# A windowed-attention and block-attention kernel on eight cores: the first core of each sequence starts 96 columns later in its buffers, and two branches work on the needed columns only

## The chip, the cores and the metric

The kernel runs on the 8 cores of one Trainium2 chip, each core by itself, without talk between them. The metric is device microseconds of the slowest core. The kernel before takes 154.06 us (median of 3 runs, 153.99 to 154.13).

## What is computed

Four sequences of 1024 tokens, 128 features each. A layer norm is taken once; two branches read its result `xn`:

```
xn = layernorm(x)
s  = block_attention(xn)        # 16 heads of 8, causal inside blocks of 32 tokens, rotary, then Wout
f  = xn
for l in range(2):              # two layers
    h = shift_token(f)          # the upper 64 features come from the token before
    q, k, v = split(h @ wqkv[l])
    q, k = l2norm(q) * q_scale, l2norm(k) * k_scale    # 8 heads of 64, then rotary with xpos
    f = f + local_attention(q, k, v) @ wo[l]           # windows of 64: own window and the one before
    h = layernorm(shift_token(f)) * lg + lb
    a, g = split(h @ w1[l] + b1[l])                    # 341 hidden
    f = f + (a * gelu(g)) @ w2[l] + b2[l]
out = x + s * silu(f)
```

## The kernel before

Two cores share a sequence. Each works on 640 columns (tokens lie along the free dimension, features on the 128 partitions): the even core on tokens 0 to 639, of which it keeps 516, the odd core on tokens 384 to 1023, of which it keeps the last 508. The 132 columns in common are a halo: a window and a shifted token back, for each of two layers. The 640 columns are 5 tiles of 128 for attention, and three chunks (`CHUNKS`: 256, 256 and 128 columns) for the norm, the projections of the block branch and the feed-forward.

The work is cut into steps with a name and a number. `PE_STEPS`, `ACT_STEPS`, `DVE_STEPS` and `POOL_STEPS` (L119 to L183) list the order of the steps on each engine, and the `B_...` tables above them say which of the 8 banks of the matmul output memory each step writes. An engine takes its list strictly in order; a step waits on semaphores for its inputs, and a matmul step waits in `take` (L430) until the last readers of its bank are done. The names of the steps, by stage:

- Norm, per chunk: `n_centre` (TensorE, L467), `n_square` (ScalarE), `n_variance` (TensorE), `n_logarithm` and `n_inverse` (ScalarE), `n_scale` (VectorE, L899, writes X), `n_shift` (ScalarE), `input_high` and `input_low` (VectorE, L966 and L971), which split the shifted input into two fp32r parts for the projections. `warm` steps are matmuls on a constant whose result nothing reads.
- Layers, per tile i (0 to 9, five in each layer): `q_project`, `k_project`, `v_project` (TensorE, three fp32r matmuls of 512 columns each), squares, `q_sum`/`k_sum` and `q_multiply`/`k_multiply` (VectorE, two 512-column operations each), adds and scales on GpSimd, `q_turn`/`k_turn` (transposes), `scores`, `maxima` and `subtract` (VectorE, two of each per tile), `p_turn` (transposes, two per tile), `exps`, `values`, `normalise`, `o_turn`, `output`, `x_add`.
- Feed-forward, per chunk f (0 to 5): `f_centre` 1 matmul, `f_variance` 1, `f_ups` three steps of two, `f_down` 3, so 11 matmuls; on VectorE `f_scale`, three `f_hidden`, `f_add`; on ScalarE squares, logarithms and `f_gate`.
- Block branch: `a_project` (four per chunk), `a_multiply` (VectorE, L908), `a_rotate` and `a_expand` (GpSimd); per tile t `a_scores` (4 mask matmuls and 16 products of 32 by 32 operands), `a_values` (16), `a_turn` (4), `a_output` (16), `a_out_turn`, `a_out_project`, and on VectorE `a_maxima`, `a_subtract`, `a_spread`, `a_normalise`.
- End: `gate_tanh`, `gate_product`, `gate`, and a store per chunk.

Each fp32 matmul stands in the profile as two matmul instructions. Line L443 is the helper that issues every matmul, L452 the one for transposes, so tiles are told apart by the names of their operands. All loads are issued by SyncE at the start, in the order of the code.

Of the kernel before, what the change touches and what calls it, by code (L numbers as in the profile page):

```python
# [98 lines left out]
B_Y = (4, 0, 5, 7, 6, 0, 1, 5, 6, 0)

B_FSTAT = (0, 2, 3, 1, 6, 0)
B_FUP = (0, 5, 0, 2, 3, 4, 1, 2, 6, 5, 3, 0, 5, 7, 0, 1, 5, 7)
B_FY = (6, 5, 5, 3, 0, 1)
B_FBIAS = (4, 5)
# [3 lines left out]
    n_centre:0 warm:0 warm:1 warm:2 n_variance:0 warm:3 warm:4 warm:5 warm:6 warm:7 warm:8 warm:9 warm:10 warm:11  # L108
    warm:12 warm:13 warm:14 warm:15 q_project:0 n_centre:1 q_project:1 n_centre:2 k_project:0 k_project:1
    a_project:0 n_variance:1 n_variance:2 a_project:1 a_project:2 a_project:3 a_project:4 a_project:5 a_project:6  # L110
    a_project:7 v_project:0 v_project:1 a_project:8 q_project:2 q_project:3 k_project:2 k_project:3 a_project:9
    q_turn:0 q_turn:1 f_bias:0 f_bias:1 q_project:4 k_turn:0 a_project:10 a_project:11 k_project:4 v_project:2
    v_project:3 k_turn:1 scores:0 k_turn:2 scores:1 q_turn:2 q_turn:3 p_turn:0 p_turn:1 scores:2 values:0 k_turn:3
    p_turn:2 p_turn:3 o_turn:0 scores:3 output:0 values:1 p_turn:4 p_turn:5 q_turn:4 o_turn:1 values:2 k_turn:4
    output:1 a_scores:0 p_turn:6 p_turn:7 o_turn:2 scores:4 f_centre:0 v_project:4 f_variance:0 values:3 output:2
    f_ups:0 f_ups:1 o_turn:3 f_ups:2 a_scores:1 output:3 f_down:0 a_turn:0 a_turn:1 p_turn:8 p_turn:9 f_centre:1
    a_scores:2 k_project:5 k_project:6 q_project:5 f_variance:1 values:4 a_values:0 a_values:1 q_project:6 f_ups:3
    f_ups:4 f_ups:5 a_values:2 a_output:0 o_turn:4 k_turn:5 q_turn:5 output:4 f_down:1 a_turn:2 f_centre:2
    scores:5 a_output:1 v_project:5 f_variance:2 q_project:7 k_project:7 q_project:8 k_turn:6 q_turn:6 a_values:3  # L119
    f_ups:6 f_ups:7 f_ups:8 scores:6 k_project:8 p_turn:10 p_turn:11 f_down:2 v_project:6 values:5 v_project:7  # L120
    q_project:9 a_out_turn:0 p_turn:12 p_turn:13 o_turn:5 k_project:9 q_turn:7 values:6 k_turn:7 v_project:8
    output:5 a_output:2 o_turn:6 scores:7 output:6 a_out_turn:1 v_project:9 q_turn:8 f_centre:3 a_values:4
    f_variance:3 k_turn:8 p_turn:14 k_turn:9 p_turn:15 q_turn:9 scores:8 scores:9 f_ups:9 f_ups:10 f_ups:11
    values:7 p_turn:16 p_turn:17 f_down:3 o_turn:7 values:8 p_turn:18 p_turn:19 output:7 o_turn:8 values:9
    a_scores:3 output:8 o_turn:9 a_out_turn:2 a_out_project:0 f_centre:4 output:9 a_scores:4 f_variance:4
    f_centre:5 a_out_project:1 a_turn:3 f_variance:5 a_out_project:2 a_turn:4 f_ups:12 a_output:3 a_output:4
    f_ups:13 f_ups:14 f_ups:15 f_ups:16 f_ups:17 f_down:4 a_out_turn:3 a_out_turn:4 f_down:5 a_out_project:3
    a_out_project:4
# [1120 lines left out]
```

## Time and profile before

| | |
|---|---|
| median of 3 runs | 154.06 us |
| profiled execution: its own time | 154.22 us |
| profiled execution: span of the slowest core (core 5) | 152.4 us |
| spans of the 8 cores | 149.3 to 152.4 us |
| busy on core 5: TensorE, VectorE, ScalarE, GpSimd | 140.4, 122.4, 92.8, 62.5 us |

The profile is of one execution. Its page lists busy time per engine, the busy tenths in 40 slices with the clock granted to TensorE, and groups of instructions with the idle time ahead of them and what ended it. A busy engine is one with an instruction in flight. The lower of TensorE's two levels, 1.2 GHz, shows as a granted clock of 0.50, the upper, 2.4 GHz, as 1.00.

### The profile page before, as it was taken

The numbers are of one execution on the slowest core, as the hardware profiler recorded it, in microseconds if no ns is written. First come the engines' busy times: TensorE is split into PE (matmuls) and PEld (weight loads), VectorE is DVE, ScalarE is ACT, GpSimd is POOL, SyncE is SP. The second block draws the span as 40 slices with busy tenths as digits, with TensorE's granted clock in tenths as the row PEclk, the third lists the DMA queues.
The fourth block names the chain that finished last, engine by engine and source line by source line (L and its number), as shares of the span: only waits on it lengthen the run. The fifth ranks groups of instructions, "written<-read, shape, count | busy, mean of one in ns | idle before, by whom it ended". The sixth has DMA issues, their size and how long they took to land.

```text
span 152.4 us, 4815 instructions; the slowest of 8 cores (149.3 to 152.4 us)
## 1 busy us (share of the span) xinstructions
PE 140.4 (92%) x1809; PEld 116.4 (76%) x1809; DVE 122.4 (80%) x256; ACT 92.8 (61%) x201; POOL 62.5 (41%) x67
## 2 busy tenths in 40 slices
PE   0799799989999999999999989999999999999980
PEld 0798578867888887877788876888988888887860
DVE  3238999988689899767999999999986797466684
ACT  3263868744589344685756855968636964437940
POOL 0059589958693941020466080604787000000000
PEclk9999999955999999999999999999999999999997
DMA  5999965100103100002000003004131000000011
GB/s 70 242 292 322 302 216 127 38 2 15 24 0 74 37 4 0 4 16 54 6 4 0 0 4 76 0 0 113 31 68 43 4 0 4 0 0 4 6 34 52
DMA packets 5734, 8.74 MB, mean 57 GB/s; under 512 B 656, under 2 KB 2832, under 8 KB 5712
## 3 DMA queue, kind: packets, MB, share of 16 engines
q1 hardware_dynamic: 5712, 8.44, 20.6%
q8 instruction: 15, 0.25, 0.7%
q14 instruction: 7, 0.06, 0.1%
HBM read 5.58 MB, written 0.33 MB: 39 GB/s over the span
## 4 chain that ended last, share of the span: by engine, by line
PE 71%; DVE 4%; issue 2%; ACT 1%; DVEq 0%
PE ps L443 54%; PE ps L452 17%; DVE lsplit L966 1%; DVE R L1067 1%; DVE smax L1010 0%; DVE ksin L1002 0%; DVE prob L1019 0%; DVE A_OUT L1081 0%; DVE kcos L1004 0%; ACT A_OUT L762 0%; DVE R L1041 0%; DVE x_in L1083 0%; ACT tanh L859 0%; DVE A_OUT L1076 0%; DVEq L331 0%
## 5 line engine op out<-in xcount | busy, mean ns | idle before, releaser
L443 PE MATMUL ps<-wqkv,lsplit 128*128 128x512 f32 x90 | 27.9, 441 | 0.7 <-DVE lsplit L971 0.5
L443 PEld LDWEIGHTS ps<-wqkv,lsplit 128*128 128x128 f32 x90 | 16.9, 203 | 5.1 <-issue 1.4
L1157 POOL TENSOR_TENSOR kr<-kcos,ksin 128x512 f32<-128x512 f32 x10 | 13.2, 1317 | 14.8 <-DVE kcos L1004 13.2
L1150 POOL TENSOR_TENSOR qr<-qr,rnorm 128x512 f32<-128x512 f32 x10 | 10.6, 1062 | 10.0 <-ACT rnorm L791 9.9
L443 PE MATMUL ps<-fx,w 128*128 128x256 f32 (+3 forms) x72 | 14.7, 350 | 0.0
L1010 DVE TENSOR_REDUCE smax<-ps 128x4 f32<-128x512 f32 x20 | 12.8, 683 | 2.3 <-PE ps L443 2.2
L822 ACT ACTIVATE pT<-ps 128x512 f32<-128x512 f32 x20 | 11.0, 600 | 5.5 <-PE ps L452 5.5
L1145 POOL TENSOR_TENSOR qr<-qcos,qsin 128x512 f32<-128x512 f32 x10 | 12.8, 1278 | 3.5 <-DVE qcos L983 2.9
L698 ACT ACT_TABLE_LOAD x10 | 12.8, 1283 | 0.9 <-PEq L1241 0.7
L1019 DVE TENSOR_TENSOR prob<-ps,smax 128x512 f32<-128x512 f32 x20 | 12.8, 680 | 0.0
L443 PEld LDWEIGHTS ps<-fx,w 128*128 128x128 f32 (+1 forms) x72 | 10.9, 178 | 2.3 <-issue 0.6
L1136 POOL TENSOR_TENSOR kexp<-kR,const 128x512 f32<-128x512 f32 x5 | 5.4, 1091 | 16.1 <-PE ps L443 16.1
L443 PEld LDWEIGHTS ps<-VB,pT 128*64 128x64 f32 x160 | 10.1, 137 | 2.4 <-issue 2.2
L443 PE MATMUL ps<-V,pT 128*64 128x65 f32 x160 | 11.5, 224 | 0.0
L443 PE MATMUL ps<-VB,pT 128*64 128x65 f32 x160 | 11.5, 224 | 0.0
L443 PE MATMUL ps<-oT,wo 128*128 128x128 f32 x80 | 11.2, 282 | 0.0
L827 ACT ACTIVATE oT<-ps 128x512 f32<-128x512 f32 x10 | 6.0, 597 | 8.4 <-PE ps L452 8.4
L1162 POOL TENSOR_TENSOR kr<-kr,rnorm 128x512 f32<-128x512 f32 x10 | 10.5, 1050 | 1.3 <-ACT rnorm L791 1.1
L452 PE MATMUL ps<-const,prob 128*128 128x128 f32 x80 | 10.9, 276 | 0.0
L443 PEld LDWEIGHTS ps<-oT,wo 128*128 128x128 f32 x80 | 9.8, 191 | 1.2 <-issue 0.7
L443 PE MATMUL ps<-kT,qT 64*64 64x128 f32 x320 | 10.5, 269 | 0.0
L443 PEld LDWEIGHTS ps<-V,pT 128*64 128x64 f32 x160 | 10.1, 137 | 0.0
(117 smaller groups left out, 334.5 us busy)
## 6 DMA issues: line engine op xcount, KB each, us to landing
VB<-V SPq DMA_DIRECT2D x19, 130.0 KB, 2.4
wqkv_in<-in_wqkv SPq DMA_DIRECT2D x6, 256.0 KB, 7.0
w_in<-in_w SPq DMA_DIRECT2D x1, 682.0 KB, 9.9
ltab<-in_ltab SPq DMA_DIRECT2D x2, 320.0 KB, 6.7
arot<-in_arot SPq DMA_DIRECT2D x1, 640.0 KB, 9.3
wo<-in_wo SPq DMA_DIRECT2D x1, 512.0 KB, 13.3
awt<-in_awt SPq DMA_DIRECT2D x1, 384.0 KB, 8.4
w<-in_w SPq DMA_DIRECT2D x1, 384.0 KB, 13.8
```

The source lines that it names most:

```text
L443: return nc.tensor.matmul(out_, l, r, start=start, stop=stop, skip_group_check=True)
L452: return nc.tensor.matmul(out_, in_, ident, is_transpose=True, start=True, stop=True, skip_group_check=True)
L698: act.add_instruction(mybir.InstLoadActFuncSet(name=nc.get_next_instruction_name(), engine=mybir.EngineType.Activation, act_func_set_id=wh ...
L822: nc.scalar.activation(pT[:, grp, :], ps[:, B_PT[n], :], ACT.Exp).then_inc(l_exp[grp], 1)
L827: nc.scalar.activation(oT[:], ps[:, B_OT[i], :], ACT.Copy).then_inc(l_oT, 1)
L1010: v.tensor_reduce(smax[:, i % 2, PAIRS * grp:PAIRS * (grp + 1)], ps[:, B_S[2 * i + grp], :].rearrange("p (s k) -> p s k", s=PAIRS), AX_X, ...
L1019: v.tensor_tensor(prob[:, i % 2, grp, :].rearrange("p (s k) -> p s k", s=PAIRS), ps[:, B_S[2 * i + grp], :].rearrange("p (s k) -> p s k", ...
L1136: g.tensor_tensor(kexp[:, t % 2, :].rearrange("p (b h k) -> p b h k", b=BLKS, h=INGRP), tile(kR, t).rearrange("p (b k) -> p b k", b=BLKS). ...
L1145: g.tensor_tensor(qr[:, i % 2, :], qcos[:], qsin[:], ALU.add).then_inc(l_qadd, 1)
L1150: g.tensor_tensor(hd(qr[:, i % 2, :]), hd(qr[:, i % 2, :]), rnorm[:, i % 2, 0:HEADS].unsqueeze(2).broadcast_to([P, HEADS, HD]), ALU.mult). ...
L1157: g.tensor_tensor(kr[:, i % 2, :], kcos[:], ksin[:], ALU.add).then_inc(l_kadd, 1)
L1162: g.tensor_tensor(hd(kr[:, i % 2, :]), hd(kr[:, i % 2, :]), rnorm[:, i % 2, HEADS:2 * HEADS].unsqueeze(2).broadcast_to([P, HEADS, HD]), AL ...
```

## The change

The even core's 640 columns now hold tokens -96 to 543 (`LEAD` = 96, the first 96 are zeros), of which columns 96 to 611 are kept; the odd core's columns are as before. With that, columns 0 to 63 are no longer needed after the first layer's attention on either core, and columns 0 to 95 no longer at the output. The parts:

- The input chunks are 128, 256, 256 columns (`ICHUNKS`) and no longer 256, 256, 128. Tile 0 alone hangs on the first chunk; tile 1 now hangs on the second.
- The feed-forward's first chunk is columns 64 to 255 (192 columns) in layer 0 and 96 to 255 (160) in layer 1 (`FCHUNKS`). The gate and the stores follow layer 1.
- The block branch starts at column 96 (`ACHUNKS`): its first projections have 32 columns, and its tile 0 one block of 32 instead of four. That tile's `a_scores` has one mask matmul and four products, `a_values` 4 matmuls, `a_turn` 1 and `a_output` 4.
- Local attention has three masks and no longer two, by a wider load and one more copy on ScalarE.
- `keep_or_clear` multiplies half a column by 1 or 0, twice: behind `x_add` of layer 1's tile 0 and behind the first `f_add`.
- Thirteen `warm` steps instead of sixteen, and new orders and banks throughout.

```diff
+LEAD = 96
-CHUNKS = [(t, min(CW, TOKENS - t)) for t in range(0, TOKENS, CW)]
+ICHUNKS = [(0, P), (P, CW), (P + CW, CW)]
+WHOLE = [(t, min(CW, TOKENS - t)) for t in range(0, TOKENS, CW)]
+ACHUNKS = [(LEAD, P - LEAD)] + ICHUNKS[1:]
+FCHUNKS = [[(max(t, first), t + w - max(t, first)) for t, w in WHOLE] for first in (WIN, LEAD)]
...
+        def input_chunk(t):
+            return (t + 1) // TPC
+        def a_blocks(t):
+            return range(BLKS) if t else range(LEAD // ABLK, BLKS)
+        def split_chunk(n):
+            return (WHOLE if n // NCH else ICHUNKS)[n % NCH]
...
             def a_scores(t):
-                for g in range(GROUPS):
-                    take(B_ASCORE[t] + g, (a_sub, t + 1))
-                for g in range(GROUPS):
-                    mm(ps[:, B_ASCORE[t] + g, 0:P], ident_bf[:], amask[:], True, False)
+                banks = [B_ASCORE[t] + g for g in range(GROUPS)] if t else [B_ASCORE[t]]
+                for bank in banks:
+                    take(bank, (a_sub, t + 1))
+                for bank in banks:
+                    mm(ps[:, bank, 0:P], ident_bf[:], amask[:], True, False)
+                if t == 0:
+                    for g in range(GROUPS):
+                        last = mm(ps[32 * g:32 * g + 32, banks[0], 0:P], qA[32 * g:32 * g + 32, LEAD:P],
+                                  kexp[32 * g:32 * g + 32, par, 0:P], False, True)
...
             def f_centre(f):
-                start, w = CHUNKS[c]
+                start, w = FCHUNKS[L][c]
...
             def masks(_):
-                for kind in range(2):
+                for kind in range(3):
...
+            def keep_or_clear(last, r, count):
+                last.then_inc(lead_in, 1)
+                dve.wait_ge(lead_in, count)
+                return v.tensor_scalar(r[64:P, LEAD:LEAD + 1], r[64:P, LEAD:LEAD + 1], keep[64:P], None, ALU.mult)
...
-        start = (core % 2) * LATER
-        mine = {**arrays, **shape_constants(start), "xT": con(x[core // 2, start:start + TOKENS].T)}
+        start = LATER if core % 2 else -LEAD
+        mine = {**arrays, **shape_constants(start), "xT": con(np.pad(x[core // 2], ((LEAD, 0), (0, 0)))[LEAD + start:LEAD + start + TOKENS].T)}
...
-    own = (slice(0, SPLIT_AT), slice(HALO, TOKENS))
+    own = (slice(LEAD, LEAD + SPLIT_AT), slice(HALO, TOKENS))
```

What the new orders do is shown at three places. First VectorE, from the first norm's product X to the last operation of `k_multiply:0` (kcos); rot is `a_multiply`, wqkv `wqkv_low`, nt the sums. Before:

```order
L899 TENSOR_TENSOR X<-sq,ps 128x256
L966 CAST lsplit<-R 128x256
L971 TENSOR_TENSOR lsplit<-R,lsplit 128x256
L913 TENSOR_TENSOR wqkv<-wqkv_in,wqkv 128x512
L988 TENSOR_REDUCE nt<-sq 128x8
L981 TENSOR_TENSOR qsin<-ps,lrot 128x512
L983 TENSOR_TENSOR qcos<-ps,lrot 128x512
L988 TENSOR_REDUCE nt<-sq 128x8
L993 TENSOR_REDUCE nt<-sq 128x8
L1002 TENSOR_TENSOR ksin<-ps,lrot 128x512
L1004 TENSOR_TENSOR kcos<-ps,lrot 128x512
```

and of the change:

```order
L929 TENSOR_TENSOR X<-sq,ps 128x128
L1003 CAST lsplit<-R 128x128
L1008 TENSOR_TENSOR lsplit<-R,lsplit 128x128
L943 TENSOR_TENSOR wqkv<-wqkv_in,wqkv 128x512 x2
L1025 TENSOR_REDUCE nt<-sq 128x8
L1030 TENSOR_REDUCE nt<-sq 128x8
L1018 TENSOR_TENSOR qsin<-ps,lrot 128x512
L1020 TENSOR_TENSOR qcos<-ps,lrot 128x512
L1039 TENSOR_TENSOR ksin<-ps,lrot 128x512
L1041 TENSOR_TENSOR kcos<-ps,lrot 128x512
```

The first chunk's three operations (X and the two halves of lsplit) have half the columns; the weight split `wqkv_low:0`, which stood ahead of them, now stands behind them, and `q_sum:1` is gone from this stretch.

Second TensorE, from `q_project:0` (wqkv,lsplit) through the first projections of the block branch (X,awt). Before:

```order
L443 MATMUL ps<-wqkv,lsplit 128x512 x3
L443 MATMUL ps<-x_in,centre_w 128x256
L443 MATMUL ps<-wqkv,lsplit 128x512 x3
L443 MATMUL ps<-x_in,centre_w 128x128
L443 MATMUL ps<-wqkv,lsplit 128x512 x6
L443 MATMUL ps<-X,awt 128x256
L443 MATMUL ps<-sq,mean_w 128x256
L443 MATMUL ps<-sq,mean_w 128x128
L443 MATMUL ps<-X,awt 128x256 x7
L443 MATMUL ps<-wqkv,lsplit 128x512 x6
```

and of the change:

```order
L462 MATMUL ps<-wqkv,lsplit 128x512 x6
L462 MATMUL ps<-mean_w 128x128
L462 MATMUL ps<-x_in,centre_w 128x256 x2
L462 MATMUL ps<-sq,mean_w 128x256 x2
L462 MATMUL ps<-X,awt 128x32 x4
L462 MATMUL ps<-awt,X 32x128 x4
L462 MATMUL ps<-X,awt 128x256 x4
L462 MATMUL ps<-wqkv,lsplit 128x512 x9
L462 MATMUL ps<-X,awt 128x256 x2
```

Only tile 0 is projected ahead of the norm of the other chunks, and `a_values:0` (awt,X, now 4 matmuls) stands here; before it came in the middle of the kernel, behind `f_variance:1`.

Third VectorE, up to the first `maxima` (smax) and `subtract` (prob). Before:

```order
L988 TENSOR_REDUCE nt<-sq 128x8
L993 TENSOR_REDUCE nt<-sq 128x8
L1002 TENSOR_TENSOR ksin<-ps,lrot 128x512
L1004 TENSOR_TENSOR kcos<-ps,lrot 128x512
L981 TENSOR_TENSOR qsin<-ps,lrot 128x512
L983 TENSOR_TENSOR qcos<-ps,lrot 128x512
L1010 TENSOR_REDUCE smax<-ps 128x4 x2
L1019 TENSOR_TENSOR prob<-ps,smax 128x512 x2
```

and of the change:

```order
L952 TENSOR_TENSOR bias<-ps,vecs 128x2x2
L953 TENSOR_TENSOR bias<-ps,vecs 85x2
L1030 TENSOR_REDUCE nt<-sq 128x8
L1018 TENSOR_TENSOR qsin<-ps,lrot 128x512
L1020 TENSOR_TENSOR qcos<-ps,lrot 128x512
L1039 TENSOR_TENSOR ksin<-ps,lrot 128x512
L1041 TENSOR_TENSOR kcos<-ps,lrot 128x512
L1047 TENSOR_REDUCE smax<-ps 128x4
L1030 TENSOR_REDUCE nt<-sq 128x8
L1047 TENSOR_REDUCE smax<-ps 128x4
L1056 TENSOR_TENSOR prob<-ps,smax 128x512 x2
L1018 TENSOR_TENSOR qsin<-ps,lrot 128x512
```

`q_multiply:4` (qsin, qcos) is gone from ahead of the maxima; it stands behind the two `subtract` now, and `k_sum:4` stands between the maxima.

## Rows read from the trace of the kernel before

**Rows 1.** Page, part 1: busy us (share of the span) xinstructions.

```profile
PE 140.4 (92%) x1809; PEld 116.4 (76%) x1809; DVE 122.4 (80%) x256; ACT 92.8 (61%) x201; POOL 62.5 (41%) x67
```

**Rows 2.** Stretches, core 5: length; PE, PEld, DVE, ACT, POOL busy; granted clock; DMA.

```profile
42.90:60.00 17.10, 16.87 (x310) 14.51 (x309) 15.79 (x31) 10.38 (x22) 9.94 (x12) 1.00 0.11 26
60.00:75.00 15.00, 15.00 (x175) 11.52 (x173) 11.02 (x24) 9.91 (x17) 2.08 (x2) 1.00 0.09 20
75.00:110.00 35.00, 34.28 (x511) 28.50 (x514) 33.52 (x66) 24.94 (x54) 16.39 (x15) 1.00 0.11 25
110.00:148.20 38.20, 37.99 (x583) 31.68 (x583) 27.90 (x64) 22.73 (x51) 6.60 (x6) 1.00 0.07 16
```

**Rows 3.** Timeline, core 5: first maxima and first p_turn; start us, us, engine.

```profile
39.29 1.29 DVE L1010 TENSOR_REDUCE smax<-ps 128x4 f32<-128x512 f32 x2 [1.78 <-PE ps L443]
...
41.89 1.04 PE L452 MATMUL ps<-const,prob 128*128 128x128 f32 x8
```

**Rows 4.** Timeline, core 0: the same two pieces.

```profile
36.20 1.29 DVE L1010 TENSOR_REDUCE smax<-ps 128x4 f32<-128x512 f32 x2
...
38.80 1.04 PE L452 MATMUL ps<-const,prob 128*128 128x128 f32 x8
```

**Rows 5.** Stretches, core 5, where the clock is low.

```profile
30.90:38.00 7.10, 6.40 (x25) 5.29 (x29) 6.18 (x15) 2.93 (x8) 4.87 (x5) 0.53 0.02 6
```

**Rows 6.** Timeline, core 5: from the first chunk's arrival to the first projection.

```profile
4.68 1.19 PE L443 MATMUL ps<-x_in,centre_w 128*128 128x256 f32 x2 [4.68 <-DMA x_in<-in_xT]
...
5.91 0.39 ACT L706 ACTIVATE sq<-ps 128x256 f32<-128x256 f32 x1 [3.88 <-PE ps L443]
...
6.15 0.56 SPq L400 DMA_DIRECT2D arot<-in_arot  x1
...
6.94 1.06 PE L443 MATMUL ps<-sq,mean_w 128*128 128x256 f32 x2
...
9.06 0.42 DVE L899 TENSOR_TENSOR X<-sq,ps 128x256 f32<-128x256 f32 x1 [1.53 <-ACT sq L717]
...
11.12 0.85 DVE L971 TENSOR_TENSOR lsplit<-R,lsplit 128x256 fp32r<-128x256 f32 x1
...
12.12 0.93 PE L443 MATMUL ps<-wqkv,lsplit 128*128 128x512 f32 x3
```

**Rows 7.** Timeline, core 5: VectorE's pieces up to the first maxima.

```profile
17.34 0.68 DVE L1004 TENSOR_TENSOR kcos<-ps,lrot 128x512 f32<-128x512 f32 x1
...
19.39 1.08 DVE L908 TENSOR_TENSOR rot<-ps,arot 128x256 f32<-128x256 f32 x3
...
20.98 0.47 DVE L966 CAST lsplit<-R 128x256 fp32r<-128x256 f32 x1
...
28.50 1.17 DVE L971 TENSOR_TENSOR lsplit<-R,lsplit 128x128 fp32r<-128x128 f32 x1
...
36.83 0.68 DVE L983 TENSOR_TENSOR qcos<-ps,lrot 128x512 f32<-128x512 f32 x1
```

**Rows 8.** DMA issues: out<-in engine op xcount, KB each, us to landing.

```profile
arot<-in_arot SPq DMA_DIRECT2D x1, 640.0 KB, 9.3
```

**Rows 9.** Groups by form, TensorE: out<-in (tiles, moving operand) xcount | busy us, mean ns.

```profile
L443 PE MATMUL ps<-fx,w 128*128 128x256 f32 x32 | 8.1, 389 | 0.0
...
L443 PE MATMUL ps<-awt,X 128*32 128x128 f32 x160 | 5.2, 275 | 0.0
...
L452 PE MATMUL ps<-const,pA 128*128 128x128 f32 x20 | 2.8, 272 | 0.0
...
L443 PE MATMUL ps<-kexp,qA 32*32 32x128 f32 x160 | 2.5, 280 | 0.0
...
L443 PE MATMUL ps<-fx,w 128*128 128x128 f32 x16 | 2.2, 281 | 0.0
L443 PE MATMUL ps<-vexp,pTA 128*32 128x36 f32 x160 | 2.2, 201 | 0.0
L443 PE MATMUL ps<-amask,ident_bf 128*128 128x128 bf16 x20 | 1.9, 219 | 0.0
```

More of the change, by code:

```diff
@@ L99 @@
[L99 to L104, printed above, removed]
-PE_STEPS = """
[L108 to L128, printed above, removed]
@@ L170 @@
-    f_scale:4 f_scale:5 gate_product:0 a_normalise:3 a_normalise:4 f_hidden:12 f_hidden:13 f_hidden:14 f_hidden:15
-    gate:0 f_hidden:16 f_hidden:17 f_add:4 f_add:5 gate_product:1 gate_product:2 gate:1 gate:2
+    zeros:0 constants:0 n_scale:0 input_high:0 input_low:0 wqkv_low:0 wqkv_low:1 q_sum:0 k_sum:0 q_multiply:0
+    k_multiply:0 n_scale:1 wqkv_low:2 a_multiply:0 a_multiply:1 a_multiply:2 n_scale:2 input_high:1 a_multiply:3
+    input_low:1 a_multiply:4 a_multiply:5 a_multiply:6 a_multiply:7 input_high:2 a_spread:0 q_multiply:1 q_sum:1
@@ new lines @@
+    input_low:2 k_sum:1 k_multiply:1 f_bias_add:0 q_sum:2 a_multiply:8 a_multiply:9 q_multiply:2 q_sum:3 k_sum:2
+    k_multiply:2 a_multiply:10 a_multiply:11 f_bias_add:1 k_sum:3 q_multiply:3 k_multiply:3 maxima:0 k_sum:4
+    maxima:1 subtract:0 subtract:1 q_multiply:4 maxima:2 maxima:3 subtract:2 subtract:3 a_spread:1 q_sum:4
+    normalise:0 maxima:4 maxima:5 k_multiply:4 maxima:6 maxima:7 subtract:4 subtract:5 normalise:1 subtract:6
+    subtract:7 a_maxima:0 a_subtract:0 x_add:0 wqkv_low:3 wqkv_low:4 x_add:1 normalise:2 normalise:3 f_scale:0
@@ new lines @@
+    maxima:8 maxima:9 subtract:8 subtract:9 f_hidden:0 f_hidden:1 f_hidden:2 a_maxima:1 x_add:2 x_add:3
+    a_subtract:1 f_add:0 input_high:3 input_low:3 a_normalise:0 a_maxima:2 wqkv_low:5 f_scale:1 a_subtract:2
+    k_sum:5 q_sum:5 k_multiply:5 q_multiply:5 normalise:4 k_sum:6 q_sum:6 f_hidden:3 q_multiply:6 f_hidden:4
+    f_hidden:5 k_multiply:6 x_add:4 maxima:10 maxima:11 subtract:10 f_add:1 input_high:4 input_low:4 subtract:11
+    a_normalise:1 f_scale:2 a_spread:2 a_spread:3 k_multiply:7 q_multiply:7 k_sum:7 f_hidden:6 f_hidden:7
@@ new lines @@
+    f_hidden:8 maxima:12 q_sum:7 maxima:13 f_add:2 input_high:5 subtract:12 input_low:5 subtract:13 k_sum:8
+    q_sum:8 k_multiply:8 q_multiply:8 normalise:5 q_sum:9 q_multiply:9 normalise:6 k_sum:9 k_multiply:9 maxima:14
+    maxima:15 subtract:14 a_normalise:2 x_add:5 x_add:6 subtract:15 maxima:16 maxima:17 subtract:16 subtract:17
+    f_scale:3 maxima:18 maxima:19 subtract:18 subtract:19 normalise:7 normalise:8 x_add:7 f_hidden:9 f_hidden:10
+    f_hidden:11 a_spread:4 normalise:9 a_maxima:3 a_subtract:3 x_add:8 a_maxima:4 a_subtract:4 x_add:9 f_scale:4
@@ L463, in n_centre @@
             def n_centre(c):
-                w = CHUNKS[c][1]
+                w = ICHUNKS[c][1]
                 pe.wait_ge(centre_made, 1)
```

331 lines of the change are left out of this document (179 added, 152 removed).

## The prediction

> **What bounds the kernel now.** I read first the page's busy times, then the stretches of core 5, the slowest, then the timelines of the places where the two engines hand over. TensorE is busy for 140.4 us of a span of 152.4 [rows 1]. The stretches show where that is the bound: from 42.9 to 60, 60 to 75, 75 to 110 and 110 to 148.2 TensorE is busy for 16.87, 15.00, 34.28 and 37.99 us, that is 104.1 of 105.3 [rows 2]. In these stretches a matmul less is time less, as long as the others follow. VectorE is the one that may not: it has 33.52 us of work in the 35 from 75 to 110, but only 11.02 in the 15 from 60 to 75 [rows 2].
>
> Ahead of 42.9 it is the other way round. The first `p_turn` starts at 41.89 on core 5 and at 38.80 on core 0, in both 2.60 us after the first `maxima` [rows 3, 4]. On core 0 that `maxima` starts without any wait of VectorE; on core 5 VectorE had waited 1.78 us for TensorE, whose clock was granted at 0.53 from 30.9 to 38, so nearly all of that time at 1.2 GHz [rows 3 to 5]. From the end of `k_multiply:0` at 18.02 to the end of `q_multiply:4` at 37.51 VectorE runs without a wait: 19.5 us of its own work [rows 7]. So the time splits in two: up to the first `p_turn` VectorE's queue decides, with the clock as a disturbance, and from there to the last matmul it is TensorE's work.
>
> The sum is made against the profiled execution, 154.22 us with a span of 152.4; the median of the runs, 154.06, lies 0.16 lower.
>
> **Part 1: TensorE's work behind the first `p_turn`.** Ahead of `p_turn:0` both lists hold the same steps, except that `a_values:0` has moved there. What is left behind it shrinks by these:
>
> - Feed-forward of the first chunk, 11 matmuls, so 22 instructions. 256 columns take 8.1/32 = 0.253 us, 128 columns 2.2/16 = 0.138 [rows 9], so 0.90 ns a column. Layer 0 loses 64 columns: 22 x 64 x 0.90 = 1.27 us. Layer 1 loses 96: 1.90 us.
> - `a_values:0`: 5.2/5 = 1.04 us a tile [rows 9]. It is quartered, and moved to the front, where TensorE has holes: all 1.04 go.
> - `a_scores:0`: mask matmuls 1.9/20 = 0.095 each, three fewer, 0.29; products 2.5/5 = 0.50 a tile, to a quarter, 0.37 [rows 9].
> - `a_turn:0`: three of four transposes at 2.8/20 = 0.14, so 0.42 [rows 9]. `a_output:0`: 2.2/5 = 0.44 to a quarter, 0.33 [rows 9]. Its last turn and projection at 32 columns: 96 x 2 x 0.90 ns = 0.17, say 0.2.
>
> Together 5.8 us. Not all of it can be cashed. What falls away before 75 us (layer 0's feed-forward, scores and turn of tile 0, 2.35 us) lies where VectorE has 4 us of holes. What falls away from 75 to 110, `a_values:0`, `a_output:0` and the last pieces of tile 0, is 1.57 us in a stretch where VectorE is busy for 96%. VectorE gets some relief there too, as tile 0's spread, maxima and subtract shrink, but it has `q_multiply:4` (1.2 us) to catch up behind the first `subtract`. I put the loss at 1.5; its ends are 0 and 3.9, which is all that TensorE saves ahead of 110. Layer 1's 1.90 lies behind 110, where VectorE has 27.90 of 38.2 [rows 2], and counts in full.
>
> The two `keep_or_clear` wait for the operation just ahead on their own engine. None such is in the trace; they cost at least nothing and at most two of the 0.47 us of a 256-column cast [rows 7], though they have one column; I take 0.2 in all.
>
> **Part 2: the front.** On core 5 the first x chunk is there at 4.68, and its split ends at 11.12 + 0.85 = 11.97, 7.3 us later [rows 6]. Of that, `n_variance:0` stands 0.64 behind three warm matmuls (square done at 6.30, matmul at 6.94 [rows 6]); the new order has it ahead of them. The rest, 6.65 us, is operations whose columns halve. For matmuls half the columns take 0.138 instead of 0.253 [rows 9]; ScalarE and VectorE have more fixed cost. The gain is at least 0.64 and at most 0.64 + 3.3; I take a third of the rest, so 2.9. The weight split, which was hidden before, now stands behind and takes 0.5 of it back: the first projection starts near 9.7, not 12.12, 2.4 earlier. The three warm matmuls that go filled a wait and cost nothing.
>
> `k_multiply:0` then ends at 18.02 - 2.4 - 0.6 (`q_sum:1` now comes later) = 15.0. Next but two is `a_multiply:0`, which needs the table arot: issued at 6.15, landed 9.3 later, 15.45 [rows 6, 8]. VectorE reaches it near 16.0, so it fits with half a microsecond to spare; a later landing would go on one for one, since `n_scale:2` and `input_high:1`, and through them `q_project:1` and all of tile 1, are queued behind this wait. From there to the first `maxima` the 19.5 us lose `q_multiply:4` (1.2), get `q_sum:1` (0.6), lose 4 x 96 columns of `a_multiply` (three of 256 take 1.08 [rows 7]: 0.5) and get 0.3 for the wider norm of the last chunk and the moved, quartered `a_spread:0`: 18.7. Maxima at 33.7, first `p_turn` 2.6 later, at 36.3, if TensorE is ready. On the slowest core it wasn't, by 1.8 us, and I leave that wait in: 38.1 against 41.9, a gain of 3.8. The ends are 5.6, without the wait, and 0, if what delays the front now delays it to the same moment.
>
> Within this, the split of x is the least certain piece. A 256-column cast took 0.47 us, yet a 128-column subtraction 1.17 while GpSimd was working [rows 7]. All four late splits now have 256 columns; I leave their sum as it is, near 3 us. Were each held to 1.2, it would be 4.8, the front's gain 2.0 and the time 148 us. The Trainium skill, SBUF — State Buffer, section "Who interferes with whom", says that a VectorE operation which uses both read ports and a GpSimd operation lock each other out for a whole instruction. By that rule, which the two rows agree with, the outcome hangs on where the new GpSimd order puts its operations, and the slow figure would be drawn more often as the front gets denser.
>
> The third mask is one more 512-column copy on ScalarE, which is busy for 61% [rows 1], in a queue that waits for VectorE there; its 64 KB come behind arot in the load queue. If that cover were gone it would cost about 0.6 us, once. The tail after the last matmul, 4.2 us of span, keeps its steps. On VectorE the feed-forward and gate lose columns too, without being waited for.
>
> **Sum:** 154.22 - 3.8 (front) - 5.8 (matmuls) + 1.5 (not cashed) + 0.2 (clears) = 146.3, and 0.16 off for the median: **146.1 us**. Its own range is 144 to 148.
>
> **The rivals.**
>
> - *VectorE paces the whole middle.* For it speaks the 33.52 of 35 us [rows 2]; against it the 4 us of holes just ahead. All 3.9 us of matmuls ahead of 110 are lost instead of 1.5: 148.5 us.
> - *The front does not move.* If tile 1, which now waits for the second chunk's whole norm, or the low clock holds the first `p_turn` at the old 41.9, the 3.8 are lost: 149.9 us. For it speaks that TensorE's wait on core 5 came from the clock and not from its queue [rows 3, 5]; against it that core 0, without such a wait, shows VectorE's work alone as the bound [rows 4].
> - *The clock stays low: slower than before.* On core 5 the granted clock was 0.53 for 7.1 us, after a front in which TensorE kept waiting [rows 5]. The new front gives TensorE less to do and drops three warm matmuls. Each microsecond of low clock where TensorE is the bound costs half a microsecond of work. The 8 us of gain are gone once 16 us more of it lie behind the first `p_turn`; with 20 us more the time is 156.1. Against it: the clock was at 1.00 in all four stretches from 42.9 on [rows 2], since there TensorE is never idle for long. The Trainium skill, TensorE: Matmul & The Clock Gate, section "HAM oscillation — how this bites in real kernels", tells that matmul work in short bursts between waits can lose the clock again and again, each time at a cost. The trace shows one such fall per core, not several.
> - *Better.* TensorE is ready at 36.3 and every matmul saved counts: 154.06 - 5.6 - 5.8 + 0.2 = 142.9.
> - *It doesn't do what it says.* The new order shows the narrow forms on every engine, so only a balance of gains and waits would give the old time.
>
> **How the numbers follow.** The forecast, 0.60; VectorE in the middle, 0.16; the front stays, 0.12; better, 0.05; low clock, 0.05; the old time, 0.02. All but the last two are faster: 0.93. The range goes from 142.9 to 150.2: the front's case has to be in, as 0.12, 0.05 and 0.02 left out together with part of the better case would be over 2 in 10. Within 0.2% (0.3 us, about what a measurement of this kernel can tell from no change) 0.02, slower 0.05.
>
> **What would show it.** Right: first `maxima` at 33 to 36 us and first `p_turn` at 36 to 39 on all cores; from there to the last matmul about 102 us instead of 106; matmul forms of 192 and 160 columns at about 0.20 and 0.17 us an instruction; TensorE's waits from 75 to 110 in place of 0.7 now at 1 to 2.5 us, for VectorE. Wrong: a first `p_turn` after 40, waits of TensorE over 4 us behind it, or a clock below 1.00 in any stretch behind it.

## The result, and the profile after

The change takes the kernel from 154.03 to 149.11 us (medians of four runs each; ratio 0.9686, 95% interval 0.9656 to 0.9715). The forecast was 146.1 us with a range of 142.9 to 150.2; the time lies in the upper part of that, outside the forecast's own 144 to 148 and near the rival called "the front does not move" (149.9). Of about 8 us forecast 4.9 came. Two later executions, one of e7 (162.36 us) and one of the kernel before (169.49), show cores of one die at a granted clock of 0.81 to 0.83 and are left out of the ratios and of e7's time.

The profiled execution of the changed kernel took 149.28 us, span 147.5 on core 5, again the slowest. Its page, busy times and, by engine, the chain of work that ended last, beside [rows 1]:

```profile
PE 134.8 (91%) x1725; PEld 112.6 (76%) x1725; DVE 118.7 (80%) x258; ACT 92.5 (63%) x202; POOL 61.7 (42%) x67
...
PE 62%; DVE 18%; issue 9%; ACT 5%; DMA 2%; DVEq 1%; SPq 0%; ACTq 0%
```

TensorE has 5.6 us less to do and is busy for nearly the same share (91%, before 92%). The stretches of core 5 from the first `p_turn` (41.37) to the end of the last matmul, with the same columns as [rows 2], the last row over all of it:

```profile
41.37:60.00 18.63, 18.62 (x323) 16.17 (x321) 16.40 (x33) 11.70 (x24) 9.45 (x10) 1.00 0.17 38
60.00:75.00 15.00, 14.76 (x212) 12.09 (x211) 12.96 (x30) 9.57 (x19) 0.00 (x0) 1.00 0.01 3
75.00:110.00 35.00, 34.37 (x461) 28.32 (x459) 33.00 (x66) 25.93 (x57) 23.11 (x21) 1.00 0.15 33
110.00:143.40 33.40, 32.69 (x500) 28.03 (x499) 23.45 (x60) 20.22 (x46) 1.74 (x2) 1.00 0.03 9
41.37:143.42 102.05, 100.45 (x1491) 84.62 (x1489) 85.83 (x185) 67.42 (x143) 34.30 (x32) 1.00 0.09 21
```

Behind the first `p_turn` the time came out as forecast: 102.05 us where the kernel before took 106.1, with the clock at 1.00 throughout. Ahead of it, it did not. The front of core 5, TensorE's timeline from the first x chunk to tile 1's projections (start us, us, engine; in brackets its wait and who ended it), beside [rows 6]:

```profile
4.93 0.77 PE L462 MATMUL ps<-x_in,centre_w 128*128 128x128 f32 x2 [4.93 <-DMA x_in<-in_xT]
6.07 0.79 PE L462 MATMUL ps<-sq,mean_w 128*128 128x128 f32 x2 [0.37 <-ACT sq L733]
6.65 5.24 PE L462 MATMUL ps<-mean_w 128*128 128x128 f32 x24
11.63 1.66 PE L462 MATMUL ps<-wqkv,lsplit 128*128 128x512 f32 x6
...
15.98 0.67 PE L462 MATMUL ps<-sq,mean_w 128*128 128x256 f32 x2 [0.87 <-DVE qcos L1020]
...
17.18 0.60 PE L462 MATMUL ps<-X,awt 128*128 128x32 f32 x4 [0.16 <-DVE kcos L1041]
17.71 0.43 PE L462 MATMUL ps<-awt,X 128*32 128x128 f32 x8
18.06 3.39 PE L462 MATMUL ps<-X,awt 128*128 128x256 f32 x8
20.89 2.92 PE L462 MATMUL ps<-wqkv,lsplit 128*128 128x512 f32 x9
```

The x chunk of half the size lands no earlier (4.93 against 4.68). The split of the input ends at 9.31, near the 9.1 that the forecast implied, but the twelve warm steps run to 11.89 and the first projection starts at 11.63 (the ends of matmuls are modelled, so pieces overlap a little). Behind a wait of 0.87 us the granted clock falls, here at 18.50, to the lower level:

```profile
14.00:18.00 4.00, 2.93 (x22) 1.88 (x20) 4.00 (x7) 3.50 (x10) 2.09 (x3) 1.00 0.97 328
18.00:21.80 3.80, 3.80 (x18) 3.00 (x11) 3.07 (x12) 1.49 (x5) 3.73 (x6) 0.57 0.89 279
21.80:28.86 7.06, 6.41 (x34) 4.88 (x33) 6.21 (x13) 4.96 (x12) 5.54 (x7) 0.99 0.29 86
28.86:41.37 12.51, 12.51 (x135) 10.13 (x136) 12.51 (x25) 9.42 (x22) 11.24 (x11) 1.00 0.15 33
```

These are stretches of core 5 with the columns of [rows 2]. The last row is the one to see: from `k_project:2` (28.86) to the first `p_turn` both engines are busy without a gap. All eight cores show such a low stretch of 3.4 us, on seven beginning between 15.8 and 18.5 us, on core 4 at 25.8.

The first `maxima` and what TensorE does up to the first `p_turn`, core 5's timeline, beside [rows 3]:

```profile
36.08 1.04 PE L462 MATMUL ps<-kT,qT 64*64 64x128 f32 x32
37.06 1.66 PE L462 MATMUL ps<-wqkv,lsplit 128*128 128x512 f32 x6
38.63 0.66 PE L471 MATMUL ps<-const,qr 128*128 128x128 f32 x4
39.22 0.41 PE L462 MATMUL ps<-lmask,ident_bf 64*64 64x512 bf16 x4
39.46 1.04 PE L462 MATMUL ps<-kT,qT 64*64 64x128 f32 x32
40.44 0.66 PE L471 MATMUL ps<-const,qr 128*128 128x128 f32 x4
40.93 0.60 PE L471 MATMUL ps<-const,kr 128*128 128x128 f32 x4
41.37 1.04 PE L471 MATMUL ps<-const,prob 128*128 128x128 f32 x8
...
37.34 0.67 DVE L1047 TENSOR_REDUCE smax<-ps 128x4 f32<-128x512 f32 x1
```

From the first `maxima` to the first `p_turn` are 4.03 us, before 2.60 [rows 3]: TensorE still has two projections, a scores step of masks and products, and three rounds of turns to work off.

### The profile page after: what moved, and what is told of

It is laid out like the page before. It is cut to its first block, busy times and chain, and to the rows that moved or that the text cites. A ratio compares the mean times of both kernels' runs of the same rounds, so it can differ in the third digit from the quotient of the medians.

```text
span 147.5 us, 4648 instructions; the slowest of 8 cores (145.5 to 147.5 us)
## 1 busy us (share of the span) xinstructions
PE 134.8 (91%) x1725; PEld 112.6 (76%) x1725; DVE 118.7 (80%) x258; ACT 92.5 (63%) x202; POOL 61.7 (42%) x67
## 4 chain that ended last, share of the span: by engine, by line
PE 62%; DVE 18%; issue 9%; ACT 5%; DMA 2%; DVEq 1%; SPq 0%; ACTq 0%
PE ps L462 47%; PE ps L471 14%; DMA x_in<-in_xT 2%; DVE R L1112 2%; DVE nt L1025 2%; DVE qsin L1018 2%; ACT L725 2%; DVE ksin L1039 2%; DVE prob L1056 1%; DVE qcos L1020 1%; DVE kcos L1041 1%; DVE hid L1103 1%; ACT gel L883 1%; ACT sq L798 1%; DVE vexp L980 1%
## 5 line engine op out<-in xcount | busy, mean ns | idle before, releaser
L462 PE MATMUL ps<-wqkv,lsplit 128*128 128x512 f32 x90 | 26.6, 422 | 0.8 <-DVE lsplit L1008 0.5
L462 PEld LDWEIGHTS ps<-wqkv,lsplit 128*128 128x128 f32 x90 | 16.0, 194 | 4.9 <-issue 1.6
L462 PE MATMUL ps<-fx,w 128*128 128x256 f32 (+7 forms) x72 | 13.0, 327 | 0.2 <-DVE R L1112 0.2
L462 PEld LDWEIGHTS ps<-kT,qT 64*64 64x64 f32 x320 | 9.4, 133 | 0.7
L471 PEld LDWEIGHTS ps<-const,prob 128*128 128x128 f32 x80 | 9.0, 141 | 0.9 <-issue 0.7
```

The costliest lines, as they stand in the source:

```text
L462: return nc.tensor.matmul(out_, l, r, start=start, stop=stop, skip_group_check=True)
L471: return nc.tensor.matmul(out_, in_, unit, is_transpose=True, start=True, stop=True, skip_group_check=True)
```

## The experiments

Each ratio is to the kernel before, timed on the same chip. "Low" counts the cores with a stretch of low clock in the front of the profile. "x to q" is from the landing of x to the first projection, "q to p" from there to the first `p_turn`, "p to end" from there to the last matmul's end; where cores differ the range over the eight is given.

| kernel | us | ratio, 95% interval | low | x to q | q to p | p to end |
|---|---|---|---|---|---|---|
| before | 154.03 | 1 | 8 | 7.1–7.8 | 27.8–29.8 | 106.0–106.1 |
| the change | 149.11 | 0.9686 [0.9656, 0.9715] | 8 | 5.9–6.7 | 29.5–29.8 | 102.0–102.2 |
| e1 six warm | 148.59 | 0.9667 [0.9626, 0.9708] | 1 | 5.2–6.2 | 28.7–30.2 | 102.1–102.3 |
| e2 early split | 148.75 | 0.9679 [0.9640, 0.9719] | 3 | 5.5–6.5 | 28.2–29.8 | 102.1–102.2 |
| e3 both | 147.69 | 0.9609 [0.9572, 0.9645] | 4 | 4.5–5.4 | 28.7–30.2 | 102.0–102.2 |
| e4 e3 and fillers | 147.11 | 0.9580 [0.9549, 0.9611] | 0 | 4.5–5.4 | 28.2–29.7 | 102.1–102.2 |
| e5 widths alone | 151.52 | 0.9862 [0.9806, 0.9919] | 8 | 7.1–7.6 | 27.3–28.8 | 104.3 |
| e7 e3 and v later | 146.81 | 0.9566 [0.9538, 0.9594] | 2 | 4.5–5.7 | 28.0–29.4 | 102.0–102.2 |
| e8 full feed-forward | 151.07 | 0.9847 [0.9812, 0.9882] | 6 | 5.4–6.5 | 28.5–29.8 | 104.4 |
| e9 narrow feed-forward only | 152.81 | 0.9934 [0.9904, 0.9963] | 5 | 7.1–7.7 | 27.3–29.8 | 104.7–105.1 |
| e10 fillers alone | 147.39 | 0.9574 [0.9536, 0.9611] | 0 | 5.3–6.7 | 28.2–28.6 | 102.0–102.1 |
| e11 all four | 146.46 | 0.9512 [0.9461, 0.9563] | 0 | 4.5–5.6 | 27.9–28.8 | 102.0–102.1 |
| e12 k_sum behind | 146.11 | 0.9496 [0.9443, 0.9549] | 0 | 4.5–4.8 | 27.9–28.2 | 102.0–102.1 |

**e1, e2, e3: what holds the first projection.** Edits to the change's lists; e3 has both.

```diff
-    n_centre:0 n_variance:0 warm:0 warm:1 warm:2 warm:3 warm:4 warm:5 warm:6 warm:7 warm:8 warm:9 warm:10 warm:11
-    q_project:0 k_project:0 warm:12
+    n_centre:0 n_variance:0 warm:0 warm:1 warm:2 warm:3 warm:4 warm:5
+    q_project:0 k_project:0 warm:6
```

that was e1, on TensorE, and this is e2, on ScalarE and VectorE:

```diff
-    n_square:0 n_logarithm:0 n_inverse:0 n_shift:0 wqkv_high:0 wqkv_high:1
+    n_square:0 wqkv_high:0 n_logarithm:0 n_inverse:0 n_shift:0 wqkv_high:1
-    n_scale:0 input_high:0 input_low:0 wqkv_low:0 wqkv_low:1
+    wqkv_low:0 n_scale:0 input_high:0 input_low:0 wqkv_low:1
```

> The changed kernel with 6 warm steps ahead of q_project:0 instead of 12. Theory A (the front's gain was lost to delays in the front itself: warm steps ahead of the first projection, GpSimd beside VectorE, the low clock on tile 1): the first projection starts at 10.3 to 10.6 us instead of 11.63, q_sum:0 at about 12.0 instead of 13.26, the first p_turn 0.8 to 1.3 us earlier than 41.37, time 147.9 to 148.3 us. Theory B (the second chunk's norm, its loads and tile 1 decide, whatever tile 0 does): q_sum:0 earlier, but n_scale:2 and q_multiply:1 where they were (18.7 and 23.9) and the time within 0.3 us of 149.1. Theory C (fewer matmuls ahead let the clock stay low for longer): the low stretch grows beyond 3.4 us and the time is 149.5 or more.

> The changed kernel with wqkv_high:0 right behind n_square:0 on ScalarE and wqkv_low:0 ahead of n_scale:0 on VectorE, so that the weight split runs in a wait, before GpSimd starts on its tables. Theory A: wqkv_low:0 takes 0.69 us at about 6.7 instead of 1.2 at 9.34, but the first projection stays behind the twelve warm steps at 11.6, so at most 0.3 us of time: 148.8 to 149.1. If the split itself, and not the warm steps, holds the first projection, it starts near 10 and the time is 148. Theory B: 149.1.

> Six warm steps and the early weight split together. Theory A: the first projection starts at about 10.3, k_project:0 doesn't wait for its weights either, q_sum:0 starts at about 11.7, the first p_turn at 39.8 to 40.3, time 147.5 to 148.0 us, and more than the two edits alone add up to. Theory B: within 0.3 us of 149.1. Theory C: a longer stretch of low clock, 149.5 or more.

e1 and e2 alone can't be told from the change (their intervals overlap it), and e1's 148.59 lies in neither of its expected ranges. Together they give 1.2 us (0.9686 less 0.9609), as theory A had it. On core 5, which has the low stretch in both runs, the first `p_turn` of e3 comes 34.7 us after x, that of the change 36.4. Two holds lay one behind the other. In e1, core 5, with the warm steps out of the way, TensorE waits for the weight split:

```profile
9.74 2.90 PE L462 MATMUL ps<-wqkv,lsplit 128*128 128x512 f32 x6 [0.71 <-DVE wqkv L943]
```

In e2, core 5, VectorE's timeline, the first split runs where GpSimd has nothing to do yet, the second beside its table work, which starts at 8.75:

```profile
6.39 0.69 DVE L943 TENSOR_TENSOR wqkv<-wqkv_in,wqkv 128x512 fp32r<-128x512 f32 x1 [3.48 <-ACT wqkv L774]
...
9.57 1.24 DVE L943 TENSOR_TENSOR wqkv<-wqkv_in,wqkv 128x512 fp32r<-128x512 f32 x1
```

The same operation takes 0.69 us alone and 1.24 in company. The Trainium skill, SBUF — State Buffer, section "Who interferes with whom", says that a VectorE instruction with two inputs in SBUF contends with a GpSimd instruction that reads SBUF; these two rows agree with it.

Theory A holds, B falls: on all seven cores of e1 without a low stretch, and on all eight of e10 below, the first `maxima` come 18.8 us behind the end of `k_multiply:0`, so tile 1 comes earlier when tile 0 does. Of theory C something is true, in another place than expected: the six projections of e1 took 2.90 us on core 5 instead of the change's 1.66, which takes back 1.2 of the 1.5 us by which they started sooner behind x. The column of the granted clock shows 1.00 in both. But the trace's first clock record, a 1.00, stands at 14.41 us in e1 and at 11.67 in the change, and the column counts all time ahead of it as 1.00: e1's projections ran ahead of that record, at the lower rate. Fewer warm steps start the projections earlier and slower.

**e4 and e10: the low clock.** Five warm steps in TensorE's waits, onto a bank that is free there; e4 on top of e3, e10 on the change itself:

```diff
-B_WARM = (2, 2, 2, 2, 2, 2, 2, 2, 2, 2, 2, 2, 2)
+B_WARM = (2, 2, 2, 2, 2, 2, 2, 2, 2, 2, 2, 2, 2, 7, 7, 7, 7, 7)
...
-    n_centre:2 n_variance:1 n_variance:2 a_project:0 a_project:1
-    a_project:2
+    n_centre:2 n_variance:1 warm:13 warm:14 warm:15 n_variance:2 a_project:0 a_project:1
+    warm:16 warm:17 a_project:2
```

> The kernel of e3 (six warm steps, early weight split) with five more warm steps in TensorE's waits between n_variance:1 and a_project:2. In the run of e3 four of eight cores had a stretch of low clock between 13 and 28 us, in that of e1 one, in that of e2 three, in that of the changed kernel all eight. Theory D (the low clock is a lost part of the front, about 1.4 to 2 us on a core that it hits, and it falls because TensorE waited just before): with the waits filled at most two cores show it, and the time is 146.3 to 147.2 us, since the slowest core is then one without it. Theory E (the clock does not follow these waits): four or more cores show it, 147.5 to 147.9 us. If the five steps are themselves in the way of n_variance:2 and a_project:2, the first maxima come 0.3 to 0.6 us later on cores without a fall, 148.0 to 148.3.

> The changed kernel itself, with its twelve warm steps and its late weight split, and only the five warm steps in TensorE's waits between n_variance:1 and a_project:2 added. In the profile of the changed kernel all eight cores show 3.6 us of low clock between 14 and 26 us, and the way from the first projection to the first p_turn is 29.5 to 29.8 us; three cores of e2 without it show 28.2. Theory D: no core or at most two show it here, that way is 28.2 to 28.7, and the time is 1.1 to 1.5 us lower than that of the changed kernel: 147.2 to 147.9 us. Theory E (the steps of e4 had no part in it, and the early split and the six warm steps kept the clock): four or more cores show it, and the time is within 0.4 us of the changed kernel's.

Theory D holds for what the fillers do. e10 is the clean one: nothing but these five steps, 1.7 us less (0.9686 to 0.9574). In the four executions of the change 27 of 32 cores have a mean clock of 0.990 or less (a low stretch of 3.4 us takes 0.012 off the mean), in the six of e10 none of 48. Core 5's stretches, columns of [rows 2]:

```profile
14.00:18.00 4.00, 3.80 (x33) 3.27 (x32) 4.00 (x11) 3.28 (x10) 3.11 (x4) 1.00 0.91 277
18.00:22.00 4.00, 4.00 (x20) 3.36 (x19) 3.04 (x11) 2.94 (x7) 3.93 (x7) 1.00 0.95 315
```

and two of its timeline rows, which answer to those at 18.06 and 20.89 of the change:

```profile
17.18 1.99 PE L462 MATMUL ps<-X,awt 128*128 128x256 f32 x8
18.82 2.46 PE L462 MATMUL ps<-wqkv,lsplit 128*128 128x512 f32 x9
```

The eight matmuls take 1.99 us instead of 3.39, and the way from the first projection to the first `p_turn` 28.2 instead of 29.7. In e4 the fall is gone as well, but two cores (2 and 6) start their projections slowly, as in e1, and need 29.5 to 29.7; so e4 gains less over e3 than the fall was worth, and by its ratio it is the same as e10 (0.9580 and 0.9574): the gains of e3 and of the fillers do not add up in the time of the slowest core.

The wait alone does not make the fall. Core 5 of e2 has the same wait of 0.87 us and keeps its clock:

```profile
14.76 0.67 PE L462 MATMUL ps<-sq,mean_w 128*128 128x256 f32 x2 [0.87 <-DVE qcos L1020]
...
16.84 1.99 PE L462 MATMUL ps<-X,awt 128*128 128x256 f32 x8
```

That filling the waits prevents the fall is shown; what else decides whether it comes is not.

**e7, e11, e12: the order of the front.** e7 puts `v_project:0` behind `k_project:1` and `v_copy:0` behind `k_square:1`, on top of e3; e11 is e7 with the fillers; e12 is e11 with

```diff
-    maxima:0 k_sum:4 maxima:1 subtract:0 subtract:1 q_multiply:4
+    maxima:0 maxima:1 subtract:0 subtract:1 k_sum:4 q_multiply:4
```

> The kernel of e3 with v_project:0 behind k_project:1 on TensorE and v_copy:0 behind k_square:1 on ScalarE, so that tile 1 gets its projections first. If tile 1's way through VectorE bounds the front (theory A), q_square:1 comes 0.65 to 1.0 us earlier, VectorE's wait of 0.85 us ahead of q_multiply:1 shrinks to 0.2 or less, and the first p_turn and the time come down by 0.5 to 0.65 us: 147.0 to 147.3. If from 27 us on TensorE's backlog of products bounds it, nothing: 147.5 to 147.9.

> Six warm steps, early weight split, the five steps in the waits, and v_project:0 behind k_project:1. If the gains add up: 0.5 us for the order of v_project:0 under e4's 147.1, and no core with low clock where e7 had two, so 146.3 to 146.7 us. If e4's and e7's gains were the same one (fewer cores with low clock): 146.8 to 147.2.

> The kernel of e11 with k_sum:4 behind the first two subtract steps and no longer between the first two maxima, which lets VectorE end subtract:0 0.6 us earlier. From the first maxima to the first p_turn the changed kernel takes 4.03 us on every core, where the kernel before took 2.60. Theory F (TensorE's queue sets the 4.03: scores, two projections and four turns stand between them and run without a wait): 4.0 us again, and the time within 0.3 us of e11's. Theory G (the extra sum on VectorE sets it): 3.4 us, and 0.4 to 0.6 us less than e11.

By the ratios e7 gains 0.7 us over e3, but the intervals overlap, and some of it may be its two cores with low clock instead of four. The traces show the order's part: e11 differs from e4 by it alone, and from the end of `k_multiply:0` to the first `maxima` it takes 18.1 us on every core, e4 18.8 to 19.1. VectorE's wait ahead of `q_multiply:1` went to 0.47 us there, not to 0.2. e11 lies at 146.46, within what adding up gave. e12 is the same as e11 by its interval, and settles who sets the 4.03 us: with both maxima and both subtracts in a row, here core 1,

```profile
33.05 1.28 DVE L1047 TENSOR_REDUCE smax<-ps 128x4 f32<-128x512 f32 x2
34.25 1.28 DVE L1056 TENSOR_TENSOR prob<-ps,smax 128x512 f32<-128x512 f32 x2
...
36.16 0.66 PE L471 MATMUL ps<-const,qr 128*128 128x128 f32 x4
36.66 0.60 PE L471 MATMUL ps<-const,kr 128*128 128x128 f32 x4
37.09 1.04 PE L471 MATMUL ps<-const,prob 128*128 128x128 f32 x8
```

VectorE is done at 35.53 and the first `p_turn` starts at 37.09, still 4.04 after the maxima: theory F, TensorE's queue. By their ratios e11 and e12 are 1.8 and 2.0% faster than the change.

**e5, e8, e9: what the widths are worth.** e5 has before's orders, banks and input chunks with the narrow widths; e9 the same with a full block branch; e8 the change with a full feed-forward:

```diff
-ICHUNKS = [(0, P), (P, CW), (P + CW, CW)]
+ICHUNKS = WHOLE
-ACHUNKS = [(LEAD, P - LEAD)] + ICHUNKS[1:]
+ACHUNKS = [(LEAD, CW - LEAD)] + ICHUNKS[1:]
```

and the lists and banks of before; e9, beside e5,

```diff
-ACHUNKS = [(LEAD, CW - LEAD)] + ICHUNKS[1:]
+ACHUNKS = ICHUNKS
...
-            return range(BLKS) if t else range(LEAD // ABLK, BLKS)
+            return range(BLKS)
```

and with all four blocks, banks and products of tile 0; e8, beside the change, whose gate and stores keep their columns,

```diff
-FCHUNKS = [[(max(t, first), t + w - max(t, first)) for t, w in WHOLE] for first in (WIN, LEAD)]
+FCHUNKS = [[(max(t, first), t + w - max(t, first)) for t, w in WHOLE] for first in (0, 0)]
```

> The kernel before with the narrow widths alone: 96 columns later, feed-forward chunks of 192 and 160 columns, block branch from column 96 with one block in its first tile, but the orders, banks and input chunks (256, 256, 128) of before. By the prediction's own terms: no gain ahead of the first p_turn but what falls away in the block branch's first chunk (under 0.5 us), 5.8 us of matmuls less 1.5 to 2.5 that VectorE doesn't let through, so 149.5 to 150.5 us, with the first p_turn at 41 to 42 on core 5. If the new orders matter behind the first p_turn too (they put VectorE's work where the holes are), the narrow widths alone give only half: 151.5 to 152.5. If the orders give nothing at all: 149.0 to 149.3.

> The changed kernel with all 256 columns in the feed-forward's first chunk of both layers; gate, stores and block branch stay narrow. The prediction's terms were 1.27 us for layer 0 and 1.90 us for layer 1. If both come back in full: 152.2 us. If VectorE, not TensorE, sets the pace of layer 0's part, only layer 1's: 150.8 to 151.2. If less than a microsecond comes back, the two terms were wrong: below 150.1.

> The kernel of e5 (orders, banks and input chunks of before) with the block branch on all 640 columns and four blocks in its first tile; only the feed-forward is narrow. The prediction's terms for the block branch were 2.6 us of matmuls, of which 1.57 lie between 75 and 110 us where VectorE is busy for 96%. If TensorE bounds there: 2.6 us more than e5, 153.5 to 154.1. If VectorE does under the old orders: at most 1.0 us more than e5, 151.5 to 152.5.

From the first `p_turn` to the end of the last matmul, core 5, one stretch each, columns of [rows 2]; the kernel before:

```profile
41.89:148.03 106.14, 105.15 (x1577) 87.00 (x1575) 89.08 (x183) 68.80 (x144) 36.02 (x34) 1.00 0.09 21
```

e5:

```profile
41.09:145.35 104.26, 101.60 (x1499) 84.49 (x1497) 87.26 (x185) 67.40 (x144) 35.16 (x34) 1.00 0.09 21
```

and e8:

```profile
40.58:144.97 104.39, 103.05 (x1491) 85.69 (x1489) 86.95 (x185) 68.31 (x143) 34.33 (x32) 1.00 0.09 21
```

The narrow feed-forward takes 2.6 us of TensorE's work away (103.05 to 100.45) and 2.3 us of that stretch (104.39 to 102.05); in time the two kernels are 2.5 us apart by the ratios. e8's 151.07 lies where only layer 1's columns were expected to count, but both layers do: from the first `p_turn` to layer 1's first `f_centre` e8 takes 0.9 us longer than the change on core 5, and behind it 1.4. The widths alone give 2.2 us of time, less than half of the change: not the 149.5 to 150.5 of the prediction's terms, but the edge of the 151.5 to 152.5 that was expected if the new orders matter behind the first `p_turn` too. TensorE then waits for 2.66 us behind the first `p_turn` (104.26 less 101.60); the new orders, with their banks and input chunks, bring that down to 1.60; no run has the input chunks alone. e9 lies between its two expectations: 1.1 us slower than e5 by the ratios, of which 0.6 is behind the first `p_turn`; the rest falls in the front, where the cores with low clock differ from run to run, and is left open. Its stretch behind the first `p_turn`, core 5:

```profile
41.06:145.95 104.89, 102.71 (x1577) 86.03 (x1575) 87.98 (x185) 67.67 (x144) 36.03 (x34) 1.00 0.09 21
```

Under the orders of before, the narrow feed-forward takes 2.4 us off TensorE's work (105.15 to 102.71) and only 1.25 off the stretch (106.14 to 104.89); under the new ones it is 2.6 and 2.3. So the orders decide how much of a saved matmul becomes time. The narrow block branch takes 1.1 us off TensorE's work (102.71 to 101.60).

## Why the prediction was right and where it was not

**What bounds the kernel.** Right for the part behind the first `p_turn`, half right ahead of it. The forecast took the front for VectorE's queue, with the clock as a disturbance. Theory F and the 12.51 us without a gap on both engines show that TensorE's queue is as long there, over the last part of the front. The reading that VectorE runs from 18.02 to 37.51 without a wait passes over one idle piece of 0.29 us.

**The matmuls behind the first `p_turn`: net right, by two errors that cancel.** 5.8 saved, 1.5 not cashed and 0.2 of clears made 4.1; measured 4.1 (106.14 to 102.05). That the sum is met is luck. TensorE's busy time there fell by 4.7 only (105.15 to 100.45), and its waits grew by 0.6 (0.99 to 1.60) instead of 1.5. The terms, in groups by form of the changed kernel on core 5:

```profile
L462 PE MATMUL ps<-kexp,qA 32*32 32x128 f32 x136 | 2.4, 280 | 0.0
...
L462 PE MATMUL ps<-vexp,pTA 128*32 128x36 f32 x136 | 2.2, 200 | 0.0
L462 PE MATMUL ps<-amask,ident_bf 128*128 128x128 bf16 x17 | 1.8, 220 | 0.0
L462 PE MATMUL ps<-fx,w 128*128 128x192 f32 x8 | 1.7, 336 | 0.0
...
L462 PE MATMUL ps<-fx,w 128*128 128x160 f32 x8 | 1.4, 312 | 0.0
```

The feed-forward's matmuls cost 0.21 and 0.18 us an instruction at 192 and 160 columns (1.7/8, 1.4/8), near the 0.20 and 0.17 of the forecast; but with 256 columns they take 0.24 in e8 (7.7/32) and not the 0.253 that the saving was worked out from. The whole feed-forward saved 2.6 instead of 3.17. The block branch was sized worse. Without the move of `a_values:0` its terms come to 2.4 us; e9 and e5 show 1.1. Its small products and masks were forecast to save 0.37, 0.33 and 0.29; with [rows 9] their groups show 0.1, none and 0.1. The waits came out smaller with the new orders (e5, with before's, waits for 2.66); VectorE, too, lost 3.3 us of work in that part (89.08 to 85.83), and no run tells how much that alone is worth. The two clears take 0.21 us each on VectorE, and the trace shows no engine that waited for them.

**The front: this step failed.** Forecast 3.8 us, measured 0.5 on core 5, and on other cores the first `p_turn` came later than before (40.08 against 38.80 on core 0, 0.9 of it because x landed later). Counted from the landing of x, the median core had its first `p_turn` after 36.0 us before and after 36.2 now: the front gained nothing, and core 5's 0.5 stands against the one core of before whose low stretch was twice as long as on the others (6.8 us, not 3.4). The prediction's own sign of being wrong, a first `p_turn` after 40, came true on seven of eight cores. On core 5 the miss of 3.3 us (41.37 against 38.1) divides like this:

- x landed 0.25 later (4.93, not 4.68).
- x to the first projection took 6.70, not 5.0: 1.7. "The three warm matmuls that go filled a wait and cost nothing" counted three and overlooked the twelve that stay ahead of the first projection once the split is earlier than they are. And the weight split, priced as if alone, is slower beside GpSimd's tables and would have been the next to hold it, as e1 shows. e12's 4.5 to 4.8 shows that the 5.0 was to be had.
- First projection to first maxima took 25.7, not 24.0: 1.7. 1.4 to 1.5 of it is the low clock, as seven of e10's eight cores need 24.2 to 24.3. VectorE's queue itself was forecast well: 18.7 us from the end of `k_multiply:0` to the first `maxima`, and e10 takes 18.8, 17.9 of it busy. Before, the low stretch began at 30.8 on core 5 [rows 5]; now it lies on the block branch's and tile 1's first projections, for which VectorE waits.
- First maxima to first `p_turn` took 4.03, not 2.6 and the 1.8 of wait that was left in: 0.4 less. The allowance for TensorE was near in size, for a cause that was not seen.

So the rival with 0.12 came near in its time, in part by luck. Of its two causes the low clock is real, but it is under half of the miss; the warm steps and the weight split, as large a part, it did not name. Its other cause, that tile 1 hangs on the second chunk's norm and can't come sooner, is refuted by e1 and e10, where tile 1 follows tile 0 at the same distance. Another 0.3 us of the change's gain is the tail behind the last matmul (4.4 to 4.1 us on core 5), which the forecast left as it was. The split of x was forecast near 3 us for its four late pieces and took 2.85 (0.28, 0.43, 1.01, 1.13).

**The other rivals.** VectorE didn't pace the middle: TensorE waited 0.63 us from 75 to 110, under the 1 to 2.5 of the forecast. The clock stayed at 1.00 behind the first `p_turn`; its loss in the front cost time, though not enough to turn the sign.

## What to carry to other kernels

When a step is made earlier, list everything that stands ahead of its successor in each queue, fillers too: what filled a wait yesterday is the wait today, and a second hold can stand right behind it (0.7 us in e1). Taking fillers out has a price too: six of e1's eight cores ran their first projections at the lower rate (2.90 us and not 1.66). A front in which the first engine's work is counted must be counted on the other engine as well, up to the moment where both run without a gap. Where TensorE has a few gaps ahead of dense work, cheap matmuls in the gaps were worth more here (1.5 us to the first `p_turn`) than the gaps themselves (0.9 and 0.2 us). Two gains on different cores need not add up, as the slowest core sets the time.

## What the runs showed of the hardware

- The column of the granted clock shows 1.00 at the start, where TensorE is still at its lower rate: six projections took 2.90 us in e1 and 1.66 in the change, both at a shown 1.00. All eleven core executions of these profiles with 2.90 us ran them ahead of the trace's first clock record. The 24 warm instructions of the change, nearly all ahead of it, took 5.24 us, 0.22 each, where 128 columns take 0.14 later on [rows 9]. The Trainium skill, TensorE: Matmul & The Clock Gate, section "What's actually happening", says that half rate is the default and activity releases it; the durations and the place of the first record agree.
- Cutting the small tiled products to a quarter saved 0.08 us: the four of `a_scores:0` (8 instructions) last 0.42 us, the 16 of a whole tile (32 instructions) 0.50.
- A chunk of x of half the size landed no earlier: between 3.6 and 4.9 us on the eight cores, before between 3.7 and 4.8.
- Short waits can go ahead of a fall of the clock: on seven cores of the change it fell for 3.4 us with no wait above 0.87 us ahead of it from the first x chunk on, and with the waits filled it did not fall on any core of e4, e10, e11 and e12. That such a wait is not enough, core 5 of e2 shows.
